# A graph network on one core: the order of the products' split in the set-up, and the form of the turned one-hots in the messages

### What is the reference?

```python
h = relu(layernorm(x)); x = x + L0(h)
h = relu(layernorm(x)); x = x + L1(h)

def L0(x):                                   # three layers
    for i in range(3):
        xp  = relu(x @ lin_w[i].T + lin_b[i])
        agg = segment_sum(xp[src], dst) / max(count, 1)
        h   = agg @ linl_w[i].T + linl_b[i] + x @ linr_w[i].T
        x   = layernorm(relu(h)) if i < 2 else h
    return x

def L1(x):                                   # the "messages", with the edges' own features
    m   = relu(concat(x[src], x[dst], edge_attr) @ msg_w1 + msg_b1) @ msg_w2 + msg_b2
    agg = where(count > 0, segment_sum(m, dst) / max(count, 1), 0)
    return relu(concat(x, agg) @ upd_w1 + upd_b1) @ upd_w2 + upd_b2
```

### Which lines change?

In the set-up VectorE splits block b - 2 in round b, no longer block b - 1; the last two blocks follow after the loop, block 5 ahead of the last columns of the edge ranges (`end_columns`) and block 6 behind them. As two splits now follow each other, each waits for the one before to be through with the shared buffer `rest_b`.

In the messages, the turned one-hot is made by `scalar_tensor_tensor` with `is_equal` and then a multiplication by 1, where it was one `tensor_scalar` with `is_equal`. The added operand is one PSUM column of ones, broadcast over the 1,024 edges and set once.

```diff
         ps_left = ps_t[:, HB:HB + WIDE]
-        ps_iota = ps_t[:, 0:P]
+        ps_iota, ps_one = ps_t[:, 0:P], ps_t[:, P:P + 1]
...
                 dve.wait_ge(b_part, b + 1)
+                if b >= 1:
+                    dve.wait_ge(b_split, b)
                 link(dve.scalar_tensor_tensor(rest_b, acc, 0.0, part[0], ALU.max, ALU.subtract))
...
-                if b >= 1:
-                    split_block(b - 1)
+                if b >= 2:
+                    split_block(b - 2)
+            split_block(NB - 2)
             end_columns()
             split_block(NB - 1)
...
                     dve.wait_ge(q_added, q + 1)
-                    dve.tensor_scalar(onehot_t[:, bass.ds(q % 2, 1), :],
-                                      dtb[s % 2].rearrange("p (a e) -> p a e", a=1),
-                                      con[:, bass.ds(n + C_NODE, 1)], None, ALU.is_equal).then_inc(hot_t, 1)
+                    dve.scalar_tensor_tensor(onehot_t[:, bass.ds(q % 2, 1), :],
+                                             dtb[s % 2].rearrange("p (a e) -> p a e", a=1),
+                                             con[:, bass.ds(n + C_NODE, 1)],
+                                             ps_one.rearrange("p (a e) -> p a e", a=1).broadcast_to([P, 1, GE]),
+                                             ALU.is_equal, ALU.mult).then_inc(hot_t, 1)
...
             link(dve.tensor_copy(ps_iota, con[:, C_IOTA:C_IOTA + P]))
+            link(dve.memset(ps_one, 1.0))
```

### What does the profiler show before the change?

The page is one execution under the profiler, slowest core; times in us unless marked ns, Lnnn a source line. Parts: engine busy times, 40 slices in busy tenths (PEclk is TensorE's granted clock), DMA queues, the critical chain, the costliest instruction groups (busy, mean ns, idle before and its releaser), DMA issues.

```text
span 2710.5 us, 71932 instructions
## 1 busy us (share of the span) xinstructions
PE 2282.1 (84%) x21578; PEld 1979.5 (73%) x21579; DVE 1404.4 (52%) x4744; ACT 652.0 (24%) x1307; POOL 1676.6 (62%) x1776
## 2 busy tenths in 40 slices
PE   2488988988888999998999987778788878878786
PEld 2346766766677888887988976777677777777775
DVE  8578878877763333333443333444444544435443
ACT  1156666766640111110111110111110110101110
POOL 2024434444445777757777747777777777777774
PEclk8689999999999999999999989989999989889897
DMA  4334344344366777776777756555454555555452
GB/s 131 86 109 153 115 150 163 108 156 161 108 185 221 250 251 251 250 222 237 261 252 249 246 194 210 151 155 169 148 174 150 169 155 158 165 159 167 153 160 80
DMA packets 253825, 476.53 MB, mean 176 GB/s; under 512 B 126845, under 2 KB 191755, under 8 KB 247146
## 3 DMA queue, kind: packets, MB, share of 16 engines
q1 hardware_dynamic: 172506, 325.70, 35.0%
q0 software_dynamic: 68400, 142.83, 19.3%
q10 hardware_dynamic: 12768, 6.42, 0.8%
HBM read 384.85 MB, written 89.95 MB: 175 GB/s over the span
## 4 chain that ended last, share of the span: by engine, by line
PE 42%; DMA 13%; issue 13%; DVE 13%; POOL 11%; DVEq 5%; ACT 1%; SPq 0%; ACTq 0%; POOLq 0%
PE ps_h L705 22%; POOL rows_g L680 10%; DMA rows_g<-table,idx 5%; DMA own<-parts_dram,idxg 4%; PE ps_t L705 4%; DMA idx<-src_c 3%; PE ps_h L995 3%; PE ps_x L1023 2%; PE ps_x L705 2%; PE ps_b L1023 2%; DVE own L1475 2%; DVE own L1487 2%; POOL own L630 2%; PE ps_b L705 1%; DVEq L413 1%
## 5 line engine op out<-in xcount | busy, mean ns | idle before, releaser
L630 POOL DMA_INDIRECT own<-parts_dram,idxg x816 | 786.7, 964 | 586.5 <-PE ps_h L705 322.2
L680 POOL DMA_INDIRECT rows_g<-table,idx x832 | 807.9, 971 | 279.9 <-issue 271.0
L705 PE MATMUL ps_h<-ring,tab 128*128 128x256 bf16 (+2 forms) x7497 | 922.6, 273 | 10.8 <-issue 8.0
L705 PEld LDWEIGHTS ps_h<-ring,tab 128*128 128x128 bf16 (+1 forms) x7497 | 715.0, 99 | 139.6 <-issue 24.0
L995 PE MATMUL ps_h<-onehot,tab 128*128 x2432 | 328.0, 296 | 77.4 <-issue 56.2
L995 PEld LDWEIGHTS ps_h<-onehot,tab 128*128 128x128 f32 x2432 | 309.5, 209 | 84.0 <-issue 83.0
L1249 ACT ACTIVATE tab<-rows_g 128x1024 f32<-128x1024 f32 x104 | 109.9, 1057 | 948.2 <-DVE rows_g L1749 895.0
L1487 DVE TENSOR_SCALAR own<-iota,rows_g 128x392 bf16<-128x392 f16 x792 | 214.1, 325 | 63.7 <-issue 41.1
L705 PE MATMUL ps_h<-onehot,own 128*128 128x128 bf16 x2448 | 189.2, 219 | 25.6 <-DMA own<-parts_dram,idxg 25.4
L1724 DVE SCALAR_TENSOR_TENSOR onehot<-ps_t,con,dst_f 128x1024 f32 x152 | 194.4, 1279 | 14.9 <-issue 14.3
L705 PEld LDWEIGHTS ps_h<-onehot,own 128*128 128x128 bf16 x2448 | 162.0, 98 | 36.9 <-issue 24.7
(11 more groups left out here) (204 smaller groups left out, 2607.5 us busy)
## 6 DMA issues: line engine op xcount, KB each, us to landing
ring<-adj_dram SPq DMA_DIRECT2D x32, 3136.0 KB
tab<-edge_t SPq DMA_DIRECT2D x104, 512.0 KB
tab<-dst_g SPq DMA_DIRECT2D x104, 512.0 KB
adj_dram<-ring SPq DMA_DIRECT2D x16, 3136.0 KB, 11.0
rows_g<-table,idx POOLq DMA_INDIRECT x832
own<-parts_dram,idxg POOLq DMA_INDIRECT x816
small<-xt_dram SPq DMA_DIRECT2D x48, 192.0 KB
parts_dram<-tab SPq DMA_DIRECT2D x96, 96.0 KB
```

Of the source, the lines that this page charges most:

```text
L630: pool.indirect_dma_start(rows3[:, s.slot(i), :], None, parts_dram[s.layer % 2], bass.IndirectOffsetOnAxis(ap=idxg[:, s.odd, i:i + 1], axi ...
L680: pool.indirect_dma_start(rows_g[:, s, k, :], None, table, bass.IndirectOffsetOnAxis(ap=idx[:, s, k:k + 1], axis=0),).then_inc(gathered[s] ...
L705: return nc.tensor.matmul(at, lhs, rhs, start=start, stop=stop, skip_group_check=True)
```

### How fast was the old version?

| | value |
|---|---|
| time, median of three runs | 2706.7 us |
| time of the profiled execution | 2712.26 us |
| span of its trace | 2710.5 us |
| TensorE busy | 2282.1 us (84%) |
| VectorE busy | 1404.4 us (52%) |
| GpSimd busy | 1676.6 us (62%) |
| ScalarE busy | 652.0 us (24%) |
| DMA | 476.53 MB, mean 176 GB/s |

### What was predicted before the run?

The prediction took GpSimd's gathers to set the pace in the messages and the last split to start everything behind the set-up. 2706.7 less 20 (messages) and less 17 (set-up) gave about 2670 us, range 2656 to 2692.

### Did it help?

Run time went down by 1.2%.

The kernel after takes 2674.2 us (median of four runs, 2665.71 to 2677.92), the kernel before 2706.77 us (median of four, 2703.63 to 2710.62). The ratio is 0.988, 95% interval 0.9864 to 0.9896: 32.6 us less. The profiled execution of the kernel after took 2665.71 us, the fastest of the four; its span is 2663.9 us. That of the kernel before took 2712.26 us, 5.5 us above its median, so the two traces lie 46.6 us apart, 14 us more than the medians.

What follows compares the result with a forecast made beforehand.

Steps and rivals of the forecast that it cites:

- GpSimd's gathers set the pace: Messages: 815 gathers busy 791.5 us and idle 248.4 us, nearly all fixed 0.30 us gaps, fill the 1,040 us stretch.
- their whole excess of some 22 us: Messages: gathers' busy time over 0.944 us each, laid to the two-operand turned one-hot; removing it gains 18 to 22 us.
- VectorE's 78 us: Messages: the turned one-hot goes from 0.76 to about 1.28 us, 150 times, some 78 us, mostly off the path.
- the strongest rival: Messages: TensorE's wait for the turned one-hot paces a group, 78 us join the path, about 2768 us; slower overall given 0.06.
- The set-up: Set-up: splitting one block later removes most of VectorE's 24.1 us wait for ScalarE's first part; 16 to 18 us less.
- The first half: Set-up: 16 to 18 us less waiting, while block 5 and the edge ranges' columns still wait.
- All of it on the path: Set-up: the whole 16 to 18 us shortens the kernel, since everything behind starts from the last split.
- 20 and 17 us: Whole kernel: gains of 20 us in the messages and 17 us in the set-up, taken from 2706.7 us.

### Why was the prediction right, and where its sizes were off?

The forecast was 2670 us, 2656 to 2692, faster with a chance of 0.88; the kernel takes 2674.2 us.

**What paced the messages.** The prediction said that GpSimd's gathers set the pace, as their durations and the fixed gaps of 0.30 us fill the whole stretch. That held. In all eight kernels that were measured the time from the first gather to the last moved by what the gathers' own busy time moved, within 0.2 us: from before to after by 20.9 us against 20.8, from the kernel with the new one-hot alone to the change with its column of ones in SBUF by 41.1 us against 41.1.

**What the gathers lost.** The prediction laid their whole excess of some 22 us, their busy time over 0.944 us for each, to the two-operand one-hot beside them, and expected the messages to gain 18 to 22 us. This is the main cause of the measured outcome. With the new one-hot alone in the kernel before, the time fell by 19.0 us and the excess from 22.5 to 0.7 us; with the old one-hot made twice it rose by 25.6 us and the excess went to 43.0. The prediction took from the straight one-hot, which reads PSUM, that the new form would be harmless, but did not say which of its two traits makes it so. It is the PSUM operand: with the column of ones read from SBUF, the same three-operand instruction at the same 1.28 us held up the gathers for 41.8 us in all, and the kernel took 2713.5 us, slower than before. In the kernel after, with that column in PSUM, it was 1.7 us.

A gather that began while the 0.75 us two-operand form or the 1.27 us SBUF form ran ended 0.81 to 0.82 us after it. A gather that was already under way was stretched by the two-operand form (55 of them, to 0.12 to 0.16 us after its end), and by the SBUF form never. The Trainium skill, in "SBUF — State Buffer", section "Who interferes with whom", says that VectorE's second pair of SBUF ports is shared with GpSimd and goes to one instruction until it is through. By that section `tensor_scalar` in a two-port mode takes the pair, an instruction with two SBUF inputs takes its read side, against a GpSimd instruction that reads SBUF, and a form with at most one SBUF input outside those modes takes none of it. The page also infers that an instruction with two SBUF inputs leaves descriptor generation alone, as that needs the write side. The traces agree: the form with one tensor in PSUM left the gathers alone, the SBUF form held their beginning only, and the two-operand form held the rest of them too. That the beginning of a gather is the reading of its indices from SBUF, and that the two-operand form ran in a two-port mode, is argued from this and not shown.

**VectorE's 78 us.** The prediction expected most of them off the path. All of them were. TensorE's waits for the turned one-hot, which the strongest rival made the pace of the group at about 2768 us, did not grow in all: 101.5 us before and 86.9 after, over the two accumulators. From the list of waits in the messages (us in total, times, longest us), the kernel before and then the kernel after:

```profile
DVE rows_g L1749 <- DMA rows_g<-table,idx: 270.1, 66, 13.2
...
PE ps_b L1023 <- DVE tab L1740: 58.0, 21, 4.8
...
PE ps_x L1023 <- DVE tab L1740: 43.5, 29, 9.9
```

```profile
DVE rows_g L1754 <- DMA rows_g<-table,idx: 216.9, 65, 7.7
...
PE ps_x L1023 <- DVE tab L1743: 49.1, 27, 3.9
...
PE ps_b L1023 <- DVE tab L1743: 37.8, 19, 5.7
```

From the first gather to the last VectorE was busy for 480.8 us before and 555.3 after, in a stretch 20.9 us shorter, so its idle time fell by 95 us. Of these, 53 us are its wait for gathered rows, the first line; the rest came out of smaller waits.

**The set-up.** The prediction said 16 to 18 us, all of it on the path because everything behind starts from the last split. The first half held and was sized a little low: VectorE's wait for ScalarE fell from 24.1 to 4.1 us, the waits for ScalarE's part of block 5 (4.13 us) and for the counts of the edge ranges (4.93 us) stayed as foreseen, and the last split ends 19.5 us earlier. "All of it on the path" is the step that was off. With the moved split alone the kernel gained 12.1 us, and on top of the new one-hot the moved split gained 12.0 (2686.2 to 2674.2; 13.6 by the 32.6 and 19.0 us, each against the kernel before beside it), so 6 to 7 us were lost behind the set-up both times. The layers, from the end of the last split to the first gather, compute the same in all kernels. They took 1487.7 to 1491.4 us in three kernels with the old order, and 1498.9 and 1498.5 in two with the moved split; the third, the kernel after, took 1486.2, but in its fastest run, 8.5 us below its median. For the moved split alone the first layer's steps show the loss, in windows between ScalarE's copies of the sums, from the seventh copy to the eighteenth (us; busy time and count of TensorE, its weight loads, VectorE, ScalarE and GpSimd; granted clock, DMA share, GB/s), the kernel before and then the moved split alone, with the windows that lie between the same copies:

```profile
435.80:478.90 43.10, 37.01 (x313) 27.54 (x312) 34.19 (x170) 26.42 (x62) 17.92 (x20) 0.92 0.41 138
...
787.80:829.80 42.00, 36.46 (x429) 33.35 (x429) 13.03 (x56) 5.25 (x13) 8.73 (x10) 0.96 0.79 233
sum 394.00, PE 353.38 PEld 277.79 DVE 293.74 ACT 236.30 POOL 169.20; mean PE 35.34 PEld 27.78 DVE 29.37 ACT 23.63 POOL 16.92
```

```profile
414.00:460.10 46.10, 38.48 (x312) 28.30 (x311) 35.34 (x176) 26.45 (x61) 18.09 (x20) 0.89 0.38 128
...
773.50:817.90 44.40, 37.70 (x430) 33.98 (x429) 13.05 (x56) 5.25 (x13) 8.74 (x10) 0.92 0.75 221
sum 403.90, PE 357.24 PEld 279.77 DVE 295.58 ACT 235.96 POOL 168.27; mean PE 35.72 PEld 27.98 DVE 29.56 ACT 23.60 POOL 16.83
```

The same work takes 9.9 us longer there, after a stretch from the first copy to the seventh that was 3.0 us shorter. The mean clock is lower in the two windows that grew most (0.89 for 0.92, 0.92 for 0.96), so TensorE spent more time at the lower of its two levels. Its busy time grew by 3.9 us only. That the clock is the cause and not the company of longer waits is argued, not shown. Whether the earlier start or the new order brings it about is open too: two kernels with idle work behind the set-up were to tell them apart, but in both VectorE paused for over 6 us at one statement of the layers, which no other kernel shows.

**The sum.** 20 and 17 us were forecast, 37 in all; measured with each half alone it is 19.0 and 12.1, and 32.6 with both. The messages came as reckoned. The set-up itself gave 19.5 us where 17 were forecast, which made up for part of what was lost behind it.

### What carries over to other kernels?

Where GpSimd's indirect DMAs set the pace, look at what VectorE runs beside them: the form with fewer nanoseconds can be the dearer one. A three-operand form with one operand in PSUM was 0.5 us longer than the two-operand form and made the kernel 19 us faster, because its neighbour no longer stood still; the same instruction with that operand in SBUF made the kernel slower, so the place of the operands is to be chosen and not the opcode alone. In a queue that runs in order, work that waits for another engine goes behind work that is ready; what that gains at the end of a stage has to be measured at the end of the kernel.

### What was not expected of the hardware?

A three-operand instruction with both tensors in SBUF holds up the gathers that begin beside it as the fast two-operand form does, and for longer: 41.8 us over 152 instructions against 22.5. It does not hold those already under way, as the two-operand form does: 10.9 of that form's 22.5 us came from such gathers.

The three layers, with the same instructions, took between 1486.2 and 1498.9 us in the eight profiled executions; up to ScalarE's eighteenth copy of sums, the first of the second layer, it was 698.7 to 710.7 us. Ten idle microseconds in front of them cost the kernel 23.7, and its trace has a pause of VectorE of 6.3 us that the profile does not explain. A gain or loss of under 10 us ahead of such a stretch cannot be read from one profile.
